# First stage of a deformable-convolution and attention kernel: the products on ones between TensorE's own products are left out

**Trace summary.** One profiled execution on the slowest core, in us unless ns is written; L12 is line 12 of the kernel. 1 busy time (PEld: TensorE's weight loads), 2 busy tenths in 40 slices (PEclk: granted clock), 3 DMA queues, 4 the chain that ended last, 5 costly groups with the idle time before them and its releaser, 6 DMA issues.

```text
span 297.5 us, 5623 instructions
## 1 busy us (share of the span) xinstructions
PE 270.3 (91%) x2095; PEld 171.1 (58%) x2095; DVE 211.7 (71%) x390; ACT 166.3 (56%) x330; POOL 118.4 (40%) x115
## 2 busy tenths in 40 slices
PE   8996789898989898999999997999899998998896
PEld 8584434333433243333334565777799997757776
DVE  3959979999988998999985335187392035566695
ACT  8462889888978897888862120563221031682401
POOL 5000559799977897898771000050600000000000
PEclk9999979999999999999999999999799999999999
DMA  6723334604044004400004639900000000000001
GB/s 207 184 39 40 57 59 126 176 3 79 2 82 82 0 2 76 85 0 1 2 2 125 209 132 151 116 2 0 2 2 0 2 0 2 1 2 1 0 2 35
DMA packets 42333, 15.56 MB, mean 52 GB/s; under 512 B 39289, under 2 KB 40578, under 8 KB 42050
## 3 DMA queue, kind: packets, MB, share of 16 engines
q1 hardware_dynamic: 42306, 15.20, 24.1%
HBM read 8.24 MB, written 2.49 MB: 36 GB/s over the span
## 4 chain that ended last, share of the span: by engine, by line
PE 46%; DVE 27%; POOL 11%; ACT 9%; issue 6%; DMA 1%; SPq 0%; DVEq 0%; ACTq 0%
PE PS L1561 9%; PE PS L1338 9%; POOL prod L546 6%; DVE prod L771 4%; PE PS L1354 4%; PE PS L1402 3%; ACT hat_x L1080 3%; DVE mhat L762 2%; ACT upper L1068 2%; PE PS L1244 2%; PE PS L1537 2%; PE PS L1691 2%; PE PS L1416 2%; PE PS L1573 1%; DVE dw_part L657 1%
## 5 line engine op out<-in xcount | busy, mean ns | idle before, releaser
L771 DVE TENSOR_TENSOR prod<-PS,hat_x 128x1024 f32<-128x1024 f32 x72 | 87.3, 1213 | 2.9 <-PE PS L1338 2.6
L546 POOL TENSOR_TENSOR prod<-prod 128x512 f32<-128x512 f32 x62 | 78.8, 1281 | 18.1 <-DVE prod L771 17.9
L1338 PE MATMUL PS<-mhat,img 64*128 64x512 f32 (+1 forms) x320 | 80.6, 586 | 4.0 <-DVE prod L771 3.6
L1074 ACT ACTIVATE abs_x<-PS 128x512 f32<-128x512 f32 x72 | 43.1, 599 | 17.3 <-PE PS L1325 14.7
L1338 PEld LDWEIGHTS PS<-mhat,img 64*128 64x128 f32 x320 | 27.6, 188 | 21.6 <-issue 15.2
L1244 PE MATMUL PS<-idle 128*128 128x128 f32 x286 | 38.3, 285 | 1.0 <-POOL idle L524 1.0
L1080 ACT ACTIVATE hat_x<-abs_x 128x1024 f32<-128x1024 f32 x36 | 38.3, 1063 | 0.0
L1244 PEld LDWEIGHTS PS<-idle 128*128 128x128 f32 x286 | 35.5, 198 | 4.0 <-issue 3.0
L762 DVE SCALAR_TENSOR_TENSOR mhat<-PS,upper 128x256 f32<-128x256 f32 x72 | 30.2, 419 | 7.1 <-ACT upper L1068 6.3
L1324 PEld LDWEIGHTS PS<-rows,above 48*128 48x128 bf16 x72 | 6.7, 93 | 39.5 <-issue 39.4
L1354 PE MATMUL PS<-prod,deform 128*32 128x256 f32 x328 | 25.5, 389 | 3.2 <-POOL prod L546 2.3
(11 more groups left out here) (298 smaller groups left out, 438.0 us busy)
## 6 DMA issues: line engine op xcount, KB each, us to landing
taps<-taps_dram SPq DMA_DIRECT2D x16, 120.0 KB, 4.0
cblock<-cblock_dram SPq DMA_DIRECT2D x1, 1585.5 KB, 6.7
mix<-mix_dram SPq DMA_DIRECT2D x1, 1462.0 KB, 7.1
taps_dram<-taps_half SPq DMA_DIRECT2D x4, 256.0 KB, 3.6
taps_dram<-taps_half SPq DMA_DIRECT2D x4, 224.0 KB, 2.4
deform<-deform_dram SPq DMA_DIRECT2D x1, 788.5 KB, 6.6
matrices<-m_plus_dram SPq DMA_DIRECT2D x4, 128.0 KB, 3.8
matrices<-m_minus_dram SPq DMA_DIRECT2D x4, 128.0 KB, 3.8
```

Source lines behind the costliest of these rows:

```text
L546: nc.gpsimd.tensor_tensor(prod[:, q % NPROD, k, :, 0], prod[:, q % NPROD, k, :, 0], prod[:, q % NPROD, k, :, 1], ALU.add).then_inc(both_re ...
L771: V.tensor_tensor(prod[:, q % NPROD, k].rearrange("p h s t -> p h (s t)"), PS[:, S1 + 2 * k:S1 + 2 * k + 2, :], hat_x[:, q % NBUF], ALU.mu ...
L1074: A.activation(abs_x[:, h], PS[:, X_REP, :], ACT.Abs).then_inc(abs_x_ready, 1)
L1338: last = M.matmul(PS[:, S1 + 2 * k + h, c0:c1], img[half, b, k, :], mhat[half, q % NBUF, c0:c1], start=True, stop=True)
```

**Timings so far.**

- measured time, median of 3: 298.15 us (297.73 to 300.3)
- the profiled execution: its time, its span: 299.3 us, 297.5 us
- mean granted TensorE clock: 0.989
- busy: TensorE, VectorE, ScalarE, GpSimd: 270.3, 211.7, 166.3, 118.4 us
- products on ones (L1244), whole kernel: 286 instructions, 38.3 us busy
- of these in the first 45 us: 84 instructions, 12.4 us busy
- TensorE busy in 6 to 9, 9 to 12, 12 to 15 us: 2.98, 3.00, 3.00 us
- TensorE busy in 15 to 18, 18 to 21, 24 to 27 us: 2.35, 3.00, 2.65 us
- TensorE busy in 27 to 30, 33 to 36, 36 to 40 us: 1.06, 2.39, 2.31 us

**Task.**

```python
x = x + _L0_conv_ref(_gn(x), ...)      # the change acts here
x = _L1_conv_ref(x, ...)
t = _to_tokens(x)
t = t + _L2_attn_ref(_ln_t(t), ...)
t = t + _L2_ffn_ref(_ln_t(t), ...)
t = t + _L3_attn_ref(_ln_t(t), ...)
t = t + _L3_ffn_ref(_ln_t(t), ...)

def _L0_conv_ref(x, ...):
    x_proj = x @ w_in + b_in
    x1 = depthwise_conv3x3(x, dw_w) + dw_b
    mu = mean(x1, -1); var = mean((x1 - mu) ** 2, -1)
    x1 = gelu((x1 - mu) * rsqrt(var + EPS) * ln_g + ln_b)
    offset = x1 @ w_off + b_off
    mask = softmax((x1 @ w_msk + b_msk).reshape(n, H, W, G, P), -1)
    sampled = bilinear samples of padded x_proj at grid + offset, 9 points, 8 groups
    return (sampled * mask).sum(points) @ w_out + b_out
```

**Patch.** Five of the calls of `keep_clock` in the first stage are left out with the 34 products on ones that they issue (68 instructions). The two calls of four behind them, and all later ones, stay. Nothing that is computed for the output changes.

```diff
--- before.py
+++ after.py
@@ -1244,14 +1244,12 @@
                     M.matmul(PS[:, bank, 0:P], idle[:], idle[:], start=True, stop=True)
 
             pe.wait_ge(idle_set, 1)
-            keep_clock(6)
 
             pe.wait_ge(x_loaded, 16)
             pe.wait_ge(early_loaded, 16)
             for n in range(NB):
                 last = M.transpose(PS[:, 0, n * P:(n + 1) * P], x_tok[:, n * P:(n + 1) * P], e_("ident"))
             last.then_inc(xA_ps, 1)
-            keep_clock(14)
 
             pe.wait_ge(xn_ready, B2)
             for b2 in range(B2):
@@ -1270,12 +1268,10 @@
             pe.wait_ge(dw_part_ready, 1)
             M.matmul(PS[:, 3, :], e_("centre"), dw_part[:], start=False, stop=True).then_inc(centre_ps, 1)
 
-            keep_clock(5)
             pe.wait_ge(squared, 1)
             for n in range(NB):
                 last = M.matmul(PS[:, 4, n * BQ:(n + 1) * BQ], ln_sq[:, n * P:(n + 1) * P], e_("mean"), start=True, stop=True)
             last.then_inc(var_ps, 1)
-            keep_clock(2)
             pe.wait_ge(rstd_ready, 1)
             for n in range(NB):
                 for bq in range(BQ):
@@ -1283,7 +1279,6 @@
                     last = M.matmul(PS[bq * C:(bq + 1) * C, 5, n * P:(n + 1) * P], ln_std[:, i:i + 1].broadcast_to([P, C]),
                                     e_("ident"), start=True, stop=True)
             last.then_inc(rstd_ps, 1)
-            keep_clock(7)
 
             pe.wait_ge(gelu_ready, 1)
             pe.wait_ge(deform_loaded, 16)
```

**Outcome.** Slower: a run takes 1.1% more time than it did.

The changed kernel took 302.12 us (median; 301.63 to 302.81), the kernel before 298.7 us (297.73 to 300.3) beside it: a ratio of 1.0111, 95% interval 1.0075 to 1.0148. The loss of 3.4 us is 1.1%. The executions profiled spanned 300.5 us and 297.5 us. An execution over 1.5% longer than the shortest of its kernel is counted in the medians but not in the ratios.

What follows compares the result with a forecast made beforehand. The prediction took the first 27 us as bound by waits through loads, VectorE, ScalarE and offset arithmetic, not TensorE. Its terms, 1.2 + 0.6 + 1.2 + 0.5 - 0.3 = +3.2 us, gave 301.3 us, range 297.8 to 305.5.

Steps and rivals of the forecast that it cites:

- What bounds the stage, and that filler costs nothing there: First 27 us: waits run through loads, VectorE, ScalarE and offset arithmetic, not TensorE; removing filler frees at most 0.3 us.
- The first low stretch: From 8.3 us, projection through centring product: 4 us at half speed, about 2.0 us later, 0.8 hidden, 1.2 left.
- Turning of x and short products: First stage: the turning of x and the small variance and spread products add about 0.6 us.
- The second low stretch: From 20.5 us, offset and mask products: about 2 us later, 0.8 hidden, 1.2 left, plus about 0.5 for VectorE's first read.
- That the lag passes to the end: Main loop: full on TensorE and VectorE, so the first stage's +3.2 us reaches the end, giving 301.3 us.

**Why the prediction came out near, with terms that missed.**

The main cause of the 3.4 us is that the filler of 14 products between the turning of x and the input projection is gone. With that filler alone taken from the kernel before, the kernel took 302.91 us against 299.4 us (ratio 1.012, interval 1.0082 to 1.0158), which is as large as the loss of the whole change (1.0111). TensorE then pauses for 3.1 us while VectorE and ScalarE normalise x, and comes back at the low level: granted clock 0.50 from about 8.6 to 15.4 us, input projection 1.84 instead of 1.14 us, depthwise products 5.98 instead of 3.68 us. With both fillers ahead of the projection put back into the changed kernel the median was that of before (ratio 1.0012, 0.9984 to 1.004).

In the profiled executions of the two kernels the lag adds up as follows: 2.7 us at ScalarE's square, 1.6 us more at the copy of the turned rows, 4.7 us at the first residual sum, then 1.7 us back near 210 us, which leaves 3.0 us. The forecast was 3.2 us, but from other terms, so that its nearness is in part luck.

Point by point:

- **What bounds the stage, and that filler costs nothing there: right, with a small miss.** The prediction held that the chain runs through VectorE, ScalarE and loads, and gave 0.3 us back for delays by the filler. In the trace of the kernel before that chain holds. In that of the changed kernel each later product started exactly as late as its input: ScalarE's square 2.71 us late, the variance products 2.71 us, the spread 2.72 us, the offset and mask products 2.71 us. Nothing was given back.
- **The first low stretch, said to cost 1.2 us on the path: under-sized.** The step that failed is that only 4 us of it would be slow. The changed kernel was slow for about 7 us, an estimate: the 2.36 us that the depthwise products took longer are 4.7 us at half speed, which end at about 15.6 us and began at 8.24 us. The depthwise products alone took 6.04 instead of 3.68 us and the projection 2.07 instead of 1.14 us; the centring product ended at 17.83 instead of 14.35 us. That is 3.5 us, of which ScalarE's bias copy (15.02 us) hid 0.8 us: 2.7 us on the path. In the kernel without the filler of 14 the clock record has the low level for 6.8 us, although TensorE worked without a break from 8.3 us.
- **Turning of x and short products, said to cost 0.6 us: wrong.** The turning took 1.09 us in both kernels, as TensorE was at the low speed there before as well, with 3 us of filler ahead of it. That filler took 2.93 us for 12 instructions, 244 ns each, against 119 ns for the 28 behind (3.33 us). The short products took 1.05 and 1.08 us as before.
- **The second low stretch, said to cost 1.2 + 0.5 us: it came, and the sum of 1.7 us was met by terms that were off.** The offset and mask products took 9.07 instead of 6.09 us, 3.0 us more and not 2 us. About 1.4 us of it were hidden and not 0.8 us: 0.9 us in which TensorE had waited for VectorE's parts, and the rest behind a ScalarE instruction ahead of the copy of the turned rows. That copy went from 2.7 to 4.3 us late, so 1.6 us were added. VectorE's first read was 0.8 us later, yet its parts were ready before the products ended, so that no term came on top. With the first two fillers back and this stretch left, the rows were copied 1.8 us late (30.29 against 28.50 us), of which 0.3 us came from ahead of it.
- **That the lag passes to the end: wrong in the profiled execution of the changed kernel.** The lag was 4.4 us where the loop begins and 4.7 us at the first residual sum, but 3.0 us at the end, since the execution of before met a low clock near 210 us, called the late fall here (group of products 5.41 us) and that of the changed kernel did not (3.75 us). In the kernel without the filler of 14, whose execution had that late low clock too, the lag of 3.6 us did pass to the end. The forecast of 3.2 us was near the measured 3.4 us because a first stretch that came larger than said was offset by this and by the 0.6 us that did not come.

The two losses do not add in the measured medians. With the first two fillers back, which leaves the second stretch, no loss was measurable; with the last three back, which leaves the first, it was 2.95 us against the change's 3.4 us. The first figure is blurred by the late fall: executions of either kernel sorted by their mean granted clock suggest, as an estimate, about 1.5 us for the second stretch where both lack that fall. The trace of the kernel with the last three fillers in place shows one reason: the pause while the first rows are turned was followed by the clock at 0.50 from 31.6 to 38.5 us, where two fillers of four products took 2.07 and 2.08 us instead of 1.16 us, and the lag grew from 2.2 us at the turned rows to 4.6 us at the first residual sum. The kernel without the filler of 14 shows the same more weakly (0.50 from 32.5 to 35.9 us, lag from 2.5 to 3.6 us). So the offset and mask products ran at full speed (6.09 us) with the filler of seven ahead of them, also when it was the only one there, and the low stretch came later instead. Why the fall comes at one pause in one kernel and at the next in another was not settled, nor was what decides the fall near 210 us: it came with a first residual sum 3.6 us late (filler of 14 left out) and was missing with one 3.3 us late (34 products in the place of 14), and one execution of each kernel was profiled.

The Trainium skill, page "TensorE: Matmul & The Clock Gate", section "Part 1: The HAM clock gate (the "warmup" mystery)", says that "the default state is throttled, and activity releases the throttle." The trace agrees: TensorE's first instructions took 244 ns and those from 5 us on 119 ns. The same section says that the hardware's watch on activity runs freely and does not start anew with the kernel. The trace fits with it: with the same filler of six ahead of it the turning of x took 1.09 us in one execution and 0.63 us in another.

**What to carry to other kernels.**

Filler is worth what it does for the clock at the next dense group of products on the chain: look for the pause ahead of such a group (here 3.1 us ahead of 8 depthwise products) and price it by that group's duration at either level. Filler in other pauses may only move the low stretch to the next one (here to 31.6 to 38.5 us), and filler issued at the low level takes twice its time (244 against 119 ns an instruction); if real work queues behind it, it costs. Judge a clock effect by several executions and by the durations of equal instructions, as one profile can hold or lack a low stretch, here one worth 1.7 us.

**What was not expected of the hardware.**

- The granted clock column read 1.00 from the start of the changed kernel until 22.5 us, while the depthwise products took 6.04 instead of 3.68 us. In the kernel that had worked ahead of the pause, the same slow products (5.98 us) stand beside 0.50. A reading of 1.00 ahead of the first recorded fall is no proof of full speed; durations are.
- In the kernel without the filler of 14 a pause of 3.1 us after 4 us of work was followed by the fall, and the low level stayed for 6.8 us, in which TensorE worked without a break, against 3.4 us (39.2 to 42.6 us) in the kernel before.
